# Moving half of the last statistics of an attention from VectorE to ScalarE, and loading the root's table ahead of the barrier

**Profile.** One profiled execution on the slowest core, in us unless ns is written; L12 is line 12 of the kernel. 1 busy time (PEld: TensorE's weight loads), 2 busy tenths in 40 slices (PEclk: granted clock), 3 DMA queues, 4 the chain that ended last, 5 costly groups with the idle time before them and its releaser, 6 DMA issues. The chain is left out here.

```text
span 1486.5 us, 26237 instructions
## 1 busy us (share of the span) xinstructions
PE 1337.3 (90%) x9072; PEld 1162.3 (78%) x9072; DVE 927.8 (62%) x1983; ACT 637.9 (43%) x1177; POOL 492.7 (33%) x423
## 2 busy tenths in 40 slices
PE   6899999999697884589999847999999999999996
PEld 5689999998586773478887735888888888888885
DVE  4667888889786555758777875454444444445442
ACT  2344444444234441224445343554544444454542
POOL 4300000000014663400000024666655566666653
PEclk9999999999857998599999977999999999999998
DMA  4000000000133225100000052555544444444432
GB/s 135 18 9 15 9 15 8 0 1 1 61 140 103 86 86 159 52 15 1 2 2 2 1 202 58 117 107 109 113 104 101 99 99 102 103 102 100 105 53 29
DMA packets 51479, 97.45 MB, mean 66 GB/s; under 512 B 8705, under 2 KB 35842, under 8 KB 48962
## 3 DMA queue, kind: packets, MB, share of 16 engines
q0 software_dynamic: 29088, 45.91, 16.1%
q1 hardware_dynamic: 22306, 50.42, 10.4%
HBM read 68.12 MB, written 28.18 MB: 65 GB/s over the span
## 5 line engine op out<-in xcount | busy, mean ns | idle before, releaser
L1994 POOL DMA_INDIRECT out<-f_y,f_slot_i x128 | 212.0, 1656 | 184.8 <-ACT f_y L2114 157.4
L1985 POOL DMA_INDIRECT f_rows<-xn_rows,f_slot_i x128 | 138.1, 1079 | 61.2 <-issue 34.7
L2154 DVE TENSOR_TENSOR f_hid<-f_p_value,f_silu 128x512 f32<-128x512 f32 x128 | 88.2, 689 | 100.5 <-PE f_p_value L71 100.4
L71 PE MATMUL f_p_y<-f_w_hi,f_hid_hi 128*128 128x256 f32 x512 | 149.4, 292 | 0.0
L2103 ACT CAST f_hid_hi<-f_hid 128x512 fp32r<-128x512 f32 x128 | 79.4, 621 | 154.9 <-DVE f_hid L2154 154.9
L71 PE MATMUL f_p_y<-f_w_lo,f_hid_hi 128*128 128x256 f32 x512 | 143.3, 280 | 0.0
L71 PE MATMUL f_p_y<-f_w_hi,f_hid_lo 128*128 128x256 f32 x512 | 143.2, 280 | 0.0
L2159 DVE TENSOR_TENSOR f_hid_lo<-f_hid,f_hid_hi 128x512 fp32r<-128x512 f32 x128 | 88.7, 693 | 69.8 <-ACT f_hid_hi L2103 67.2
L910 POOL MEMSET f_tri_f<- 128x128 f32 x1 | 0.2, 204 | 329.3 <-POOLq L119 329.3
L71 PEld LDWEIGHTS f_p_y<-f_w_hi,f_hid_hi 128*128 128x128 f32 x512 | 96.2, 188 | 4.4 <-ACT f_y L2114 1.6
L71 PEld LDWEIGHTS f_p_y<-f_w_hi,f_hid_lo 128*128 128x128 f32 x512 | 97.0, 189 | 0.0
(11 more groups left out here) (391 smaller groups left out, 4009.3 us busy)
## 6 DMA issues: line engine op xcount, KB each, us to landing
f_w<-in_f_w SPq DMA_DIRECT2D x16, 1024.0 KB, 5.3
f_w<-in_f_w SPq DMA_DIRECT2D x16, 512.0 KB, 5.0
f_w_raw<-in_f_w SPq DMA_DIRECT2D x9, 512.0 KB, 5.3
a_w_raw<-in_a_w SPq DMA_DIRECT2D x8, 256.0 KB, 2.6
xn_rows<-f0a_ln_xn SPq DMA_DIRECT2D x4, 512.0 KB, 6.2
f_x_hi<-y_rows SPq DMA_DIRECT2D x8, 256.0 KB, 5.3
f_x_lo<-y_rows SPq DMA_DIRECT2D x8, 256.0 KB, 5.7
xn_rows<-router_ln_xn SPq DMA_DIRECT2D x4, 512.0 KB, 3.4
```

Of the source, the lines that this page charges most:

```text
L71: mm = pe.matmul(out, lhs, rhs, start=first and n == 0, stop=last and n == len(pairs) - 1)
L1985: pool.indirect_dma_start(out=rows[cc][:, q, :], out_offset=None, in_=rows_d, in_offset=slots(e, HALF * cc + q)).then_inc(rows_in[cc], 16)
L1994: pool.indirect_dma_start(out=out_rows, out_offset=slots(e, b), in_=y[cc][:, q, :], in_offset=None, compute_op=ALU.add).then_inc(added[b], 16)
L2154: dve.tensor_tensor(hid[f % 2][:], p_value[f % 2][:], silu[f % 2][:], ALU.mult)\
```

**Old kernel.**

- time, median of three runs: 1493.1 us
- the profiled execution's own time: 1488.2 us
- its span: 1486.5 us
- busy: PE / VectorE / ScalarE / GpSimd: 90% / 62% / 43% / 33%
- end of the first attention, last VectorE record before the barrier starts: 398.51 us
- end of the second attention, last VectorE record before the barrier starts: 857.46 us
- addition of eps to the variances (first record behind either barrier on VectorE): 399.96 us (0.18 us) and 858.71 us (0.17 us)

**Task.**

```python
def _layernorm(x, axis=-1, eps=1e-05):
    m = jnp.mean(x, axis=axis, keepdims=True)
    v = jnp.var(x, axis=axis, keepdims=True)
    return (x - m) / jnp.sqrt(v + eps)

h = _L0_tok_ref(x, ...)                      # embedding and domain correction
h = h + _L0_attn_ref(_layernorm(h), ...)     # 16 heads of 64
h = h + _L0_ffn_ref(_layernorm(h), ...)      # 8 experts, 2 per token
h = h + _L1_attn_ref(_layernorm(h), ...)     # 16 heads of 16, relative positions
h = h + _L1_ffn_ref(_layernorm(h), ...)      # 16 experts, 64 tokens each
```

**Modification.** After the last exponential of either attention ScalarE takes the root of one column of a constant, which needs the root's table. In the second attention VectorE keeps the even blocks' `bn_stats` and `bn_aggr`. The odd blocks go to ScalarE in two passes over h: a copy scaled by 1/(16 x 256) whose sum over the row is mean/16, and then a square of (mean/16 - h/16) whose sum is the variance, since 256 is the square of 16. Both passes write their elements to a buffer that is free by then. At the end VectorE multiplies the eight odd means by 16.

```diff
@@ build_attention0
+        root = lt.sb("root", [P, 1])
...
             run(act, unit)
+            act.activation(root[:], c["ident"][:, 0:1], ACT.Sqrt)
@@ build_attention1
+        even_taken, moments = sp.sem("even_taken"), sp.sem("moments")
...
             steps(step)
+
+            def mean(q, n):
+                s = 2 * q + 1
+                act.wait_ge(out_added, 8 + q + 1)
+                wait(act, moments, n - 1)
+                act.activation(prob[n % 2][:, 0:2, :].rearrange("p n c -> p (n c)"), h[:, s, :], ACT.Copy,
+                               scale=1.0 / (16 * F), accum_out=stats.mv[:, s, 0:1]).then_inc(moments, 1)
+
+            def variance(q, n):
+                s = 2 * q + 1
+                act.wait_ge(moments, n)
+                act.activation(prob[n % 2][:, 0:2, :].rearrange("p n c -> p (n c)"), h[:, s, :], ACT.Square,
+                               bias=stats.mv[:, s, 0:1], scale=-1.0 / 16,
+                               accum_out=stats.mv[:, s, 1:2]).then_inc(moments, 1)
+
+            act.activation(prob[2][:, 0, 0:1], c["ident"][:, 0:1], ACT.Sqrt)
+            for q in range(S // 2):
+                mean(q, 2 * q)
+                variance(q, 2 * q + 1)
...
             def rows_after(q):
                 dve.wait_ge(out_added, 8 + q + 1)
-                for s in (2 * q, 2 * q + 1):
-                    stats.rows(dve, s)
+                dve.bn_stats(stats.stats[:, 2 * q, :], h[:, 2 * q, :]).then_inc(even_taken, 1)
+                if q >= 1:
+                    aggregate(q - 1)
+
+            def aggregate(q):
+                dve.wait_ge(even_taken, q + 1)
+                dve.bn_aggr(stats.mv[:, 2 * q, :], stats.stats[:, 2 * q, :])
...
             rows_after(S // 2 - 1)
+            aggregate(S // 2 - 1)
+            odd_means = stats.mv[:].rearrange("p (q two) m -> p q two m", two=2)[:, :, 1, 0]
+            dve.wait_ge(moments, S)
+            dve.tensor_single_scalar(odd_means, odd_means, 16.0, op=ALU.mult)
```

**Predicted.** A short chain of VectorE, TensorE and ScalarE bounds the attentions' ends, VectorE limiting the second, ScalarE after the change. Loads 2.1 us plus moved blocks 0.4 us give 2.5 us, taken as 2.3 us: 1490.8 us, range 1489.2 to 1492.4 us.

**After the run.** New time over old: 0.997, so close to no change.

Ten runs of either kernel give 1486.9 us (1482.8 to 1489.5) against 1491.8 us (1488.7 to 1493.9) before. The ratio is 0.997 (95% interval 0.996 to 0.9979): the changed kernel is faster by 0.3%, 4.5 us by the ratio, with 3.1 to 6.0 us as the interval. The spread of either kernel's own runs, 5 to 7 us, is as large as that, so the account is made in the traces, stage by stage. The profiled execution of the changed kernel took 1482.8 us, its span is 1481.1 us.

A forecast was written before the change was run, and what follows sets the result against it.

The forecast's parts named there:

- ScalarE's chain at the end of the second attention: End of the second attention: eight blocks of two passes on ScalarE take 9.9 us and set the end, gaining 0.4 us.
- The loads: Ends of both attentions: loading the root's table earlier takes 1.28 us loads off the path, 1.1 us each, 2.1 us together.
- the 0.2 us that the prediction took off for the next stage's first transfers: Next stage: a little of the 2.5 us may be lost behind first transfers, so 2.3 us was taken.
- The tail: End of the second attention: with the odd blocks moved to ScalarE, it ends at 857.4 against 857.76 us, 0.4 us sooner.
- VectorE alone done about 3 us sooner: End of the second attention: VectorE loses 0.39 us of work per pair of blocks and would be done about 3 us sooner.
- One reading: End of the second attention, kernel before: additions into h follow each other every 1.38 us, from 846.42 to 855.38.
- The slower way: End of the second attention: a block costs 2.0 us, tail 5.7 us later, time 1496.7 us; slower by over 0.2%: chance 0.07.

**Why the time fell more than was predicted.**

The prediction was 2.3 us less; the measured ratio of 0.997 is 4.5 us (3.1 to 6.0), a median of 1486.9 us, below the lower end of the range (1489.2 us). The comparison was also against a base that had fallen: 1491.8 us is the median of ten runs of the kernel before, 1493.1 us was that of three.

Of the 1.8 us between the prediction's 2.3 us and the 4.1 us that the traces show, 1.6 us is one term, ScalarE's chain at the end of the second attention.

**The main cause.** The time falls because three pieces of the serial path at the ends of the two attentions got shorter, 4.1 us in all: the first root by 1.03 us, the last root by 1.05 us, and the tail of the second attention by 2.04 us (11.34 to 9.30 us from the first of the final additions to the end of VectorE's last record). With the two loads alone both roots have their short wait and the tail its old length; with the moved statistics alone it is the other way round; so the parts add up in the traces. The timed runs confirm the whole and the loads; for the moved statistics alone they do not show the 2.0 us (below).

**The loads: right.** The prediction gave 1.1 us for each of the two table loads of 1.28 us that stood behind a barrier, because the variances come only 0.2 us after the load begins. Measured are 1.03 and 1.05 us, and nothing of it was lost in the next stages: from the first reciprocal to the next attention 202.2 us became 202.1 us, and from the last reciprocal to the first scatter (the first transfer of expert results to the output) 63.3 us became 63.1 us. So the 0.2 us that the prediction took off for the next stage's first transfers stayed too. The Trainium skill, "ScalarE: Activation LUTs", section "What ACT_TABLE_LOAD costs", has 1283 ns for the load and some 1380 ns of drain besides. The load agrees with the 1.28 us here. A drain isn't seen on either side: the load starts 0.01 us after the work before it has ended (383.86 + 0.59, then 384.46), and the early root 0.02 us after the load (384.46 + 1.28, then 385.76). The measurement decides, and a load cost 1.3 us.

**The tail: mis-sized, and this is the step that failed.** The prediction had ScalarE set the end, which is right: with its passes left out the tail was 0.79 us shorter, and VectorE waits 0.68 us for it. It also had VectorE alone done about 3 us sooner; without the passes that was 2.83 us (11.34 to 8.51 us). But it took eight blocks of two passes for 16 x 0.62 = 9.9 us, by adding whole durations: 0.41 us for a pass and 0.21 us for the read-out of its sum. The durations of a block add up to about as much (0.40 + 0.19 + 0.51 + 0.19 = 1.29 us against 1.24 us), but it doesn't take their sum: three of the four records overlap the next one by 0.09 to 0.10 us, and a block takes 1.03 us from start to start. ScalarE's chain up to VectorE's multiplication was 8.38 us (845.02 to 853.40) instead of 9.9 us, so the tail gained 2.04 us and not 0.4 us. With one wait added, so that no block overlaps the block before it, a block took 1.23 us and the tail was 10.72 us against 9.30 us; 0.6 us of the 2.04 us was then left.

That activations overlap stood in the trace of the kernel before (timeline of ScalarE in the first attention): one of 0.63 us starts at 338.21, and the next 0.54 us later.

```profile
338.21 0.63 ACT L653 ACTIVATE a_prob<-a_prob 128x512 f32<-128x512 f32 x1 [1.75 <-DVE a_prob L710]
338.75 0.68 ACT L660 ACTIVATE a_q_k<-a_p_qk,a_bias 128x512 f32<-128x512 f32 x1
```

The Trainium skill, "ScalarE: Activation LUTs", section "What ACT_TABLE_LOAD costs", has back-to-back activations overlap by about 93 ns. The trace agrees with its 0.09 us here, and in the changed kernel a pass and the read-out behind it overlap by as much (845.02 + 0.42 against 845.35).

One reading was loose without changing the sum: the additions of the kernel before follow each other every 1.38 us only from the third on, and the first to the last are 8.96 us and not 7 x 1.38 us; the prediction took the start and the end themselves.

**The slower way didn't come.** The prediction's way to a slower kernel needed 2.0 us for a block, because the second pass waits for the first one's sum. That pass starts 0.22 us after the read-out has started (845.35 to 845.57), 0.03 us after it has ended, so the wait between them is small. The square needed no table of its own either: with the statistics moved and no early load, no load stands among the passes.

**What stays open.** The 4.1 us of the traces (a ratio of 0.9972) lies inside the measured interval. The halves were timed at 0.9979 (0.9967 to 0.9991) for the loads alone and 1.000 (0.9988 to 1.0013) for the moved statistics alone, each 0.9986 by the traces; the second misses its interval by 0.0002. TensorE's clock may have hidden the gain. The timed runs of the moved statistics had a granted clock of 0.9413 on average, those of the kernel before 0.9432, which is worth about 1.5 us by an estimate (0.8 us for each 0.001, from a straight line through 23 runs of the kernel before). In the profile of the moved statistics the first expert stage, which comes before anything that this kernel changes, was 3.7 us longer. Whether an earlier start of that stage, as the first load gives it, brings the clock back sooner couldn't be settled: two further kernels, the change without its first load and that load alone, both timed at 0.999 and allow either. By the same estimate the first of them lacks about 1 us of the 3.1 us that its trace shows even at equal clock, and the reason is not known.

**What to carry to other kernels.**

Size a chain of short instructions on one engine by the distance from start to start, taken from a place of the trace where that engine runs without waiting, and not by the sum of durations: here the predicted 1.24 us for a block was 20% too high and hid most of the gain. An engine that is idle ahead of a barrier can load the table of the first function behind it; look for such a load as the first record of a stage. Where executions differ by more than the change does, compare the stretches that the change touches in several traces, and keep the clock's stretches apart.

**What the runs showed of the hardware that was not expected.**

- The row sum of an activation is an instruction of its own, 0.19 us, which starts 0.33 us into a pass of 0.42 us. A next pass that doesn't need the sum starts 0.09 us after the read-out has started (845.98 to 846.07), one that waits for it 0.22 us after (845.35 to 845.57).
- After a pause of 1.40 us before the first attention's output projection TensorE fell to 1.2 GHz in three of the eight profiles and stayed at 2.4 GHz in five, on the same work; where it fell, the stretch to VectorE's last record was 13.7 to 13.8 us long, elsewhere 12.6 us.
- In the first expert stage the window from 460 to 480 us had a granted clock of 0.66 to 0.95 over the profiles of the kernel before, the changed kernel and the moved statistics alone; the stage was 202 us in the first two and 206 us in the last. In the profile of the change without its first load the window had 1.00, and the stage was 203 us.
